# Graph attention on eight cores: denominators inverted per half pass, adjacency and masks in double tiles

## What was changed

Denominators are inverted for each half pass (`HC` = 4 chunks): 16 halves, of which 15 go through the small transfers and the last is inverted in one piece from `ps_d`. Copy and gather stand in steps 0 and 4, reciprocal, high part and low part in steps 1 and 5 between the clips, scatter in steps 1 and 5, `rec` has two slots. Each step broadcasts and scales exactly one chunk, that of `LAG` = 7 steps before, between the two scores and between the two clips; the four broadcasts of the last pass's first half go, one into `ps_r` and three into the free score banks, at step 7. Each step adds one chunk on GpSimd. `num` has 9 slots, `ctx` three buffers. Both halves of Y use `ps_p`. Adjacency tiles are loaded two at a time (512 KB) into two slots and masked, and the log mask lowered, two at a time. `bo_row` shares `bv`'s memory and is loaded in pass 1.

```diff
-NS = 12
-RB_STEPS = {3: (0, 1), 4: (2, 3), 5: (4, 5), 6: (6, 7)}
-RE = P // (2 * NC)
+HC = NC // 2
+HALVES = 2 * NIT0
+LAG = 7
+NS = LAG + 2
+RE = P // (2 * HC)
-AS = 3
-FIRST_MASKS = 8
-MASKS = ((3, 1, 2, 2, 2, 2, 2, 2), (2, 0, 1, 1, 1, 1, 1, 2),
-         (2, 0, 1, 1, 1, 1, 1, 2), (1, 0, 1, 0, 1, 1, 1, 1), (1, 0, 2, 1, 1, 1, 1, 2), (2, 0, 1, 0, 1, 1, 1, 1))
+AS = 2
+FIRST_MASKS = 4
+MASKS = ((2, 0, 1, 1, 1, 1, 1, 1), (1, 0, 1, 0, 1, 0, 1, 1),
+         (1, 0, 1, 0, 1, 0, 1, 1), (1, 0, 0, 1, 0, 0, 1, 0), (1, 0, 1, 0, 1, 0, 0, 1), (1, 0, 0, 1, 0, 0, 1, 0))
...
 # SP, in step (it, c)
-                    if it and c == 0:
-                        gather(it - 1)
-                    if it and c == 2:
-                        scatter(it - 1)
+                    hf = (it * NC + c) // HC - 1
+                    if hf >= 0 and c % HC == 0:
+                        gather(hf)
+                    if hf >= 0 and c % HC == 1:
+                        scatter(hf)
...
 # TensorE, between the scores of step (it, c)
-                    if it and c in RB_STEPS:
-                        pe.wait_ge(rec_moved, it * 32)
-                        pe.wait_ge(scaled, (it - 1) * NC + RB_STEPS[c][0])
-                        if it % 2 and it >= 3 and c == min(RB_STEPS):
-                            pe.wait_ge(y_made, it - 2)
-                        broadcast(it - 1, RB_STEPS[c][0])
+                    old = g0 + c - LAG
+                    if old >= 0:
+                        pe.wait_ge(rec_moved, (old // HC + 1) * 32)
+                        pe.wait_ge(scaled, old)
+                        broadcast(old, ps_r[:, :])
...
+                    if not ahead and c == NC - 1:
+                        pe.wait_ge(clipped, NIT0 * 2 * NC)
+                        for k in range(1, HC):
+                            broadcast(old + k, bank[k - 1])
                     weigh(it, c)
...
-                    if it and c in RB_STEPS:
-                        if own_bank(it, c):
...
-                            pe.wait_ge(scaled, (it - 1) * NC + RB_STEPS[c][1])
-                            broadcast(it - 1, RB_STEPS[c][1])
...
 # VectorE: mask, and behind the first clip
-                dve.tensor_scalar(bound, adjt[:, g % AS, :], 0, 2 * LIM, ALU.not_equal, ALU.mult).then_inc(edged, 1)
-                dve.tensor_scalar(m01[:, jt, cols(ib)], adjt[:, g % AS, :], 0, None, ALU.is_gt).then_inc(m01_made, 1)
+                dve.tensor_scalar(bound, adjt[:, g % AS, :, :], 0, 2 * LIM, ALU.not_equal, ALU.mult).then_inc(edged, 1)
+                dve.tensor_scalar(m01[:, tiles, cols(ib)], adjt[:, g % AS, :, :], 0, None, ALU.is_gt).then_inc(m01_made, 1)
...
-                        if t == 0 and it:
-                            if c == 1:
-                                invert(it - 1)
-                            if c == 2:
-                                low_rec(it - 1)
-                            if c in RB_STEPS:
-                                scale(it - 1, RB_STEPS[c][0])
-                    if it and c == 1:
-                        high_rec(it - 1)
-                    if it and c in RB_STEPS:
-                        scale(it - 1, RB_STEPS[c][1], ps_p if own_bank(it, c) else ps_r)
+                        if t == 0:
+                            hf = (g0 + c) // HC - 1
+                            if hf >= 0 and c % HC == 1:
+                                invert(hf)
+                            if g0 + c >= LAG:
+                                scale(*divmod(g0 + c - LAG, NC), ps_r[:, :])
+                            if hf >= 0 and c % HC == 1:
+                                high_rec(hf)
+                                low_rec(hf)
...
 # VectorE, after the passes
+            for c in range(1, HC):
+                scale(last, c, ps_s[:, (c - 1) // 2, (c - 1) % 2, :])
             dve.wait_ge(den_done, NIT0 * NC // 2)
             dve.reciprocal(den[:, :], ps_d[:, :]).then_inc(inverted, 1)
-            for c in range(NC):
-                scale(last, c, tail_banks[c % len(tail_banks)])
+            for c in range(HC, NC):
+                scale(last, c, tail_banks[c % len(tail_banks)][:, :])
...
 # ScalarE
-                    if c == 0 and it:
-                        save_den(it - 1)
+                    if c % HC == 0 and it * NC + c:
+                        save_den((it * NC + c) // HC - 1)
...
 # GpSimd
-                    if it and (it, c) != (NIT0 - 1, max(RB_STEPS)):
-                        for cc in RB_STEPS.get(c, ()):
-                            if cc:
-                                add(it - 1, cc)
+                    old_it, old_c = divmod(it * NC + c - LAG, NC)
+                    if old_it >= 0 and old_c:
+                        add(old_it, old_c)
```

More of the change, by code:

```diff
@@ L126, in stage_layer0 @@
     rec_t = s.sb("rec_t", [P, 2, IB // RE], F32R)
-    rec = s.sb("rec", [BROWS, IB], F32R)
-    ctx = s.sb("ctx", [P, KC, IB])
-    xin, hb, y = (s.sb(n, [P, TI, F]) for n in ("xin", "hb", "y"))
+    rec = s.sb("rec", [BROWS, 2, IB], F32R)
+    ctx = s.sb("ctx", [P, 3, IB])
+    xin, hb, y, y_last = (s.sb(n, [P, TI, F]) for n in ("xin", "hb", "y", "y_last"))
     hnorm = s.sb("hnorm", [P, 2, NT])
@@ L164, in h2T, with ctx_of @@
         return h2T_last[:, n % 2] if n >= NI - 2 else y[:, :, :].rearrange("p t f -> p (t f)").rearrange("p (c i) -> p c i", c=KC)
-    y_last = num[:, NIT0 * NC % NS:NIT0 * NC % NS + KC, :].rearrange("p s i -> p (s i)").rearrange("p (t f) -> p t f", f=F)
     def y_of(n):
-        return y_last if n == NI - 1 else y[:, :, :]
+        return y_last[:, :, :] if n == NI - 1 else y[:, :, :]
+    def ctx_of(it):
+        return ctx[:, it % 3, :]
     def hT_of(ib, kc):
@@ L212, in nodes, with tile_of @@
         return ap[n * IB:(n + 1) * IB, :].rearrange("(t p) f -> p t f", p=P)
+    def tile_of(g, h):
+        return (g % 2) * 2 + h if g >= (HALVES - 1) * HC else h * 2 + g % 2
     def num_slot(it, c):
@@ L224, in first_masks @@
     def first_masks(b):
[L226 removed]
+        return range(FIRST_BOUNDS[b], FIRST_BOUNDS[b + 1]) if b >= 0 else ()
     def due(what, it, c):
@@ L465, in last_y @@
                 for t in range(TI):
-                    mm = pe.matmul(bank[t][:, 0:F], ctx[:, p, t * P:(t + 1) * P], woT[:, p, :],
+                    mm = pe.matmul(bank[t][:, 0:F], ctx_of(2 * (NI - 1) + p)[:, t * P:(t + 1) * P], woT[:, p, :],
                                    start=(p == 0), stop=(p == KC - 1))
@@ L494, in side @@
                 kind, n, k = use
-                if kind == "Y" and k == 0:
-                    pe.wait_ge(scaled, (2 * n + 2) * NC)
-                    project_y(n, k, ps_r)
-                    return
                 pe.wait_ge(*before(use))
@@ L536, in _ @@
                     score(0, c, t)
+            bank = [ps_s[:, 0, 0], ps_s[:, 0, 1], ps_s[:, 1, 0], ps_s[:, 1, 1]]
             for it in range(NIT0):
@@ L650, in mask @@
             def mask(g):
-                ib, jt = divmod(g, NT)
-                bound = mask_log[:, ib % 2, jt, :]
+                ib, c = divmod(g, NC)
+                tiles = slice(c * TPC, (c + 1) * TPC)
+                bound = mask_log[:, ib % 2, tiles, :]
                 dve.wait_ge(adj_in[g % AS], 16 * (g // AS + 1))
@@ L705, in add_residual_h @@
                 if n == NI - 1:
-                    dve.wait_ge(added, (NIT0 - 1) * (NC - 1))
+                    pass
                 elif n:
@@ L849, in _ @@
             dve.wait_ge(late, NC // 2 - 1)
-            dve.tensor_tensor(ctx[:, last % 2, :], ctx[:, last % 2, :], num_slot(last, NC - 1), ALU.add).then_inc(late, 1)
+            dve.tensor_tensor(ctx_of(last), ctx_of(last), num_slot(last, NC - 1), ALU.add).then_inc(late, 1)
             add_x(n - 1, 1)
@@ L1147, in _ @@
             root(1, NI - 2, 0)
-            for cc in RB_STEPS[max(RB_STEPS)]:
-                add(NIT0 - 2, cc)
             bias(NI - 1)
```

177 lines of the change are left out of this document (93 added, 84 removed).

## The program it belongs to

```python
# layer 0, 4 heads of 64, keys in 8 chunks of 256
q, k, v = h @ Wq.T + bq, h @ Wk.T + bk, h @ Wv.T + bv
scores = clip(q . k / sqrt(64), -10, 10); scores = where(mask == 0, -10, scores)
attn = softmax(scores over the 256 keys of each chunk)     # one softmax for each chunk
ctx = sum over the 8 chunks of attn @ v
x = x + (layernorm((ctx @ Wo.T + bo) + h) * gamma + beta)
# layer 1, graph attention: e = leaky_relu(ei + ej), masked by adj, one softmax over 2048 keys
x = x + elu(att @ Wh)
```

## Where the time went without the edit

| what | value |
| --- | --- |
| median of three runs | 657.8 us (657.67 to 662.33) |
| the profiled execution | 657.85 us |
| its slowest core's span, first to last instruction | 656.1 us |
| spans of the eight cores | 647.4 to 656.1 us |
| busy over the span: PE, DVE, ACT, POOL | 90%, 83%, 49%, 43% |

### One profiled run, no edit

One profiled execution on the slowest core, in us unless ns is written; L12 is line 12 of the kernel. 1 busy time (PEld: TensorE's weight loads), 2 busy tenths in 40 slices (PEclk: granted clock), 3 DMA queues, 4 the chain that ended last, 5 costly groups with the idle time before them and its releaser, 6 DMA issues. The chain is left out here.

```text
span 656.1 us, 10366 instructions; the slowest of 8 cores (647.4 to 656.1 us)
## 1 busy us (share of the span) xinstructions
PE 587.4 (90%) x3858; PEld 216.1 (33%) x3858; DVE 547.0 (83%) x722; ACT 322.4 (49%) x565; POOL 282.8 (43%) x184
## 2 busy tenths in 40 slices
PE   3899998869889888899889999898799999999975
PEld 2562222212223222334222334246433333332311
DVE  4549986996897998797897557778699999999994
ACT  2556796447555657566557565513795121201201
POOL 1304454564577695577586666872000010200201
PEclk9999999799999999899889999998999999999999
DMA  7741342113132214112103001431090001001011
GB/s 210 126 114 43 89 127 55 33 41 109 33 49 39 33 48 119 32 49 55 33 1 103 1 1 38 60 70 43 25 175 19 1 18 49 1 17 49 1 33 33
DMA packets 32003, 35.74 MB, mean 54 GB/s; under 512 B 6304, under 2 KB 22432, under 8 KB 31952
## 3 DMA queue, kind: packets, MB, share of 16 engines
q1 hardware_dynamic: 31952, 35.07, 22.6%
HBM read 30.15 MB, written 4.23 MB: 52 GB/s over the span
## 5 line engine op out<-in xcount | busy, mean ns | idle before, releaser
L1069 POOL TENSOR_TENSOR pair_sum<-ex 128x1024 f32<-128x1024 f32 x63 | 150.6, 2391 | 147.6 <-ACT ex L909 147.1
L678 DVE SCALAR_TENSOR_TENSOR ex<-ps_s,mask_log 128x1024 f32<-128x1024 f32 x128 | 153.3, 1211 | 28.6 <-PE ps_s L417 27.9
L909 ACT ACTIVATE ex<-ex 128x1024 f32<-128x1024 f32 x128 | 135.4, 1058 | 84.5 <-DVE ex L678 83.7
L417 PE MATMUL ps_s<-qT,kT 64*128 64x512 f32 x512 | 151.2, 650 | 8.9 <-DVE ex L678 8.6
L426 PE MATMUL ps_n<-ex,vt 128*32 128x512 f32 x1024 | 126.3, 612 | 0.3 <-ACT num L917 0.3
L1277 PE MATMUL ps_n<-pr,hT 128*32 128x512 f32 x1024 | 122.4, 594 | 1.7 <-DVE pr L1356 1.0
L1356 DVE SCALAR_TENSOR_TENSOR pr<-rho,tau,m 128x1024 f32<-128x1024 f32 x96 | 120.8, 1326 | 0.0
L1539 POOL TENSOR_TENSOR fill<-whall,einv 128x512 f32<-128x512 f32 x8 | 14.0, 1763 | 168.4 <-DVE einv L1380 168.4
L417 PEld LDWEIGHTS ps_s<-qT,kT 64*128 64x128 f32 x512 | 51.7, 193 | 62.0 <-DVE ex L678 32.6
L1290 PE MATMUL ps_d<-pr,vrep 128*32 128x512 f32 x480 | 62.3, 593 | 4.5 <-DVE pr L1356 4.5
L928 ACT ACTIVATE mask_log<-mask_log,minus_lim 128x512 int8<-128x512 int8 x64 | 44.1, 715 | 36.4 <-DVE mask_log L657 36.4
(11 more groups left out here) (169 smaller groups left out, 546.7 us busy)
## 6 DMA issues: line engine op xcount, KB each, us to landing
adjt<-in_adjT SPq DMA_DIRECT2D x64, 256.0 KB, 3.6
ex<-in_x SPq DMA_DIRECT2D x4, 512.0 KB, 9.4
kT<-s_er SPq DMA_DIRECT2D x1, 2048.0 KB, 14.6
rho<-s_er SPq DMA_DIRECT2D x2, 1024.0 KB, 13.6
xo<-s_x SPq DMA_DIRECT2D x4, 512.0 KB, 11.0
out<-eb SPq DMA_DIRECT2D x8, 256.0 KB, 2.3
xin<-in_x SPq DMA_DIRECT2D x3, 512.0 KB, 5.3
s_x<-y SPq DMA_DIRECT2D x3, 512.0 KB, 3.2
```

Of the source, the lines that this page charges most:

```text
L417: mm = pe.matmul(ps_s[:, t, h, :], kT[half(h), it % 2, jt * P:(jt + 1) * P], qT[half(h), it % 2, :], start=True, stop=True)
L678: dve.scalar_tensor_tensor(out=ex[:, g % EXS, t, :, :], in0=ps_s[:, t, :, :], scalar=-LIM, in1=mask_log[:, it // KC % 2, c * TPC + t, :].u ...
L909: nc.scalar.activation(e, e, ACT.Exp).then_inc(probs, 1)
L1069: nc.gpsimd.tensor_tensor(pair_sum[:, g % PSS], ex[:, g % EXS, 0], ex[:, g % EXS, 1], ALU.add).then_inc(summed, 1)
```

## On the chip

Faster: a run takes 3.5% less time than it did.

The changed kernel took 636.17 us (median of four runs, 633.42 to 637.59), the kernel before 657.73; ratio 0.9652, 95% interval 0.9598 to 0.9706. Predicted were 630.0, so 27.7 us less; 21.6 came. Some executions of any kernel here run with one die at a lower clock and some per cent longer, and are left out; for two kernels further down, the changed kernel with single masks and the one with the reciprocals moved, this leaves two times each, which are given instead of a median.

The account below looks back on a forecast made before the run. Passes 1 to 5 were held by VectorE and TensorE waiting for each other, with mask lock waits; 31 - 6 - 3 + 5.5 = 27.5 us off 657.8 gave 630, range 612 to 646.

Parts of the forecast that it names:

- Masks at 0.68 us, pairs near 1.4: Layer 0 masks on VectorE: a double mask takes 0.68 us, 28 pairs in the loop cost 38 us free against 48.
- rows 3's second picture: Pass 2 at 174.56 us: with no wait for a second scaling's broadcast before it, a mask took 0.41 us.
- Rival B: Layer 0 masks: GpSimd lock waits stay, a mask pair costs 3.9 us, 16 us come back: 646 us; chance 0.19.
- A: The forecast itself, layer 0 loop: TensorE becomes the bound, 620 to 640 us; chance 0.57.
- One broadcast in every step: Layer 0 steps: the second scaling's cross-engine wait goes (TensorE idled 21.6 us before broadcasts); two steps take 8.8 us, TensorE bound.
- Passes 3 and 5: gain 2 + 3 us: Layer 0 passes with projection Y and statistics: 46 us each instead of 48 and 49.
- The clock: Pass 1: granted clock 0.91 read as about a tenth of its time at 1.2 GHz, left at 1 us.
- Rival D: Passes 1 to 5: coupling goes, clock stays up, 10 us more gained: 620 down to 612 us; chance 0.13.
- Inversion: 6 us for the eight new places: Half-pass reciprocals at chunk 4: 0.75 us shows at each of eight new places, 6 us lost; bounds 0 and 28.
- Rival C: Half-pass inversion: transfer round trip ahead of the second clip sets the step in 15 places, 678 us; chance 0.06.
- The end: 5.5 us: End of layer 0 behind the last reciprocal: four chunks remain instead of eight, 5.5 us gained; three scalings ahead cost 0.
- Nine slots of num: 0: Layer 0 buffers: nine num slots (12 before) leave two steps between last use and reuse, cost 0.

Follow-up runs that it names:

- Runs 1 and 3: 1: only the doubling of masks, on the kernel before, 645.4 us; 3: the changed kernel with each double mask as two single ones, 651.3 and 651.5 us.
- Run 2: The kernel before with only the masks' place moved, right behind the second clip, single tiles kept: 652.5 us, ratio 0.991.
- All three moves: The changed kernel with reciprocals behind the second clip, no masks beside statistics, and tiny statistics instructions on GpSimd: 613.5 us, ratio 0.9303.
- run 7: The kernel before with the tiny statistics instructions on GpSimd instead of VectorE: 651.0 us, ratio 0.9823.

## Afterwards

### Why the prediction was right or wrong

The direction and the range were right; 22% of the gain was missing. Of its own signs, the last projection sooner behind the reciprocal came (4.6 us, 5 said) and passes 1 and 2 were near 42. The mask pairs at 1.4 us did not come (2.0), nor PE at 93% or more in all of passes 1 to 5 (89, 98, 92, 92 and 93%). By its own steps:

- **Masks at 0.68 us, pairs near 1.4.** The free duration was exact (0.68). "Nothing stands between the second clip and the masks, which makes rows 3's second picture the rule" failed. It counted with the pair sum alone, and that part came: the waits behind pair sums fell from 30.5 to 8.7 us. The adds into `ctx` remained, 11.5 us of 14.8, and the pair took 2.0 us. Rival B named the add and was given 0.19, though it had the masks yield to the pair sum; the measured time lies two fifths of the way from A's 630 to B's 646. Runs 1 and 3 showed that half as many instructions are worth 12 to 15 us, in part as plain time. Run 2 showed that the place alone is worth 5 net. The waits to be saved were also counted a little low: the mask table gives 56 tiles in the loop, not 58, and the waits before were 47 us, not 42.
- **One broadcast in every step.** TensorE's 21.6 us in front of broadcasts went, as said, and passes 1 and 2 reached 45 and 39 against 43 and 42. Pass 7 was to lose 1.5 us by it and became 1.2 longer; no run takes that apart.
- **Passes 3 and 5: gain 2 + 3 us.** This is the term that failed in size and sign: they lost 3 us each on the slowest cores, 1.2 and 2.8 on the mean of the eight. "Masks and statistics that meet in two steps add 3" was too little. Neither half of the change is the cause alone: the doubling by itself took pass 5 from 48.1 to 51.2 (pass 3: 48.6), the rest with single masks took passes 3 and 5 to 54.1 and 53.6, and the two do not add. Moving the reciprocals (49.8 and 50.4) or the masks (49.0 and 50.5) took little off passes 3 and 5. The tiny instructions of the statistics had no term of their own in the sum (1.11 us on average, 0.17 free), and on GpSimd they took 1.8 and 2.3 us off. They cost 3 us in each of these passes before as well (run 7), so they explain why the 46 was too low, not why the passes grew. All three moves together took off 6.7 and 5.9, more than each alone adds up to; how they share it, and what in the doubling and in the new order of scalings lengthens these passes, stays open. Y's wait is 4.6 us in three places on the weight loads, near the 3 taken.
- **The clock.** The prediction read pass 1's 0.91 as a tenth of its time at 1.2 GHz; it is nearly a fifth, some 10 us, and it had put the cost at 1. That the clock would fall in passes 3 to 5 (0.93 each after, 0.98, 0.95 and 0.93 before) was in no term of the forecast. In pass 3 the slowest core, at 0.93, took 2.3 us more than a core at 1.00. Rival D, in which the clock stays up, came about only with all three moves.
- **Inversion: 6 us for the eight new places.** Removing the stall from between the clips, in all fifteen places, gave about 8 us. The mechanism stands and the size is near. Which of the places gave it was not taken apart: VectorE waited in nine of them, and half of the gain came in pass 1. Not foreseen was that the low part would take 0.61 us on average. Rival C needed 3.5 us a place; 14.0 us of waiting over fifteen places is 0.9. Its argument that seven such waits of 1.4 us stood in the trace before misread, which has five.
- **The end: 5.5 us.** 3.6 came (from the last copy of pass 7, at 426.1 before and 407.4 after, to the end of the last add into ctx, 18.6 and 15.0 us): four chunks are gone, but the three scalings ahead of the reciprocal cost 1.1, which had been put at 0.
- **Nine slots of num: 0.** ScalarE waited 2.9 us for adds in two places, so the margin was smaller than said. A ring of ten was not tried; whether these waits reach the path stays open.

Sum on the profiled execution's cores: before the loop 1.7, the passes 17.0 (22 predicted), the end 3.6, together 22.3 of the 22.4 us of the span. Some of the nearness is luck: pass 2 came out 3 us better than its term, and passes 3 and 5 5 and 6 worse.

### What to carry to other kernels

An instruction that takes a lock can pay at every meeting, and each has a fixed time besides, so fewer and longer ones were cheaper in every arrangement tried here. Moving them paid in some passes and cost in others. Look at everything that the other engine runs, not only at its longest instruction, and count the tiny instructions (statistics, casts of small tiles) among those that can meet it. Where an engine must wait for a small transfer, put that wait behind the instruction that others need, not ahead of it: it cost 8 us more in the one place than in the other. When two kinds of extra work are laid over a loop by tables, check them against each other step by step.

### What the runs showed of the hardware

An instruction of 128 x 2 elements on VectorE took up to 2.4 us when GpSimd's pair sum (2.4 us) was running, and 0.17 us otherwise. Doubling a mask from 512 to 1024 elements raised its free time from 0.41 to 0.68 us, so if the rest grows with the elements, 0.14 us of it is paid by the instruction; the 0.17 us for 128 x 2 elements fit. The Trainium skill has such a fixed cost (VectorE: DVE Perf Modes, "The TRN2 errata — SBUF-src ops pay a fixed extra latency per instruction"), about 150 cycles where it was measured; at its 0.96 GHz that is an estimate of 0.16 us, and the trace agrees.

The same pass of the same execution took 49.0 us on a core with a granted TensorE clock of 1.00 and 51.3 us on one with 0.93.
